# A decoder layer on eight cores: first Q product in float32 on the loaded arrays, products ordered by high and low halves, new instruction order

## What was changed

- WARM goes from 12 to 10. The first product nQ0 of the kernel is made in float32 from the loaded arrays (no split of x or wq is waited for), as 4 float32 products in place of 12 float32r products. The first K product puts its second half in another bank, and its first half is copied and released alone. Two loads that overwrite the staging places wait for nQ0.
- OUT, DOWN, XQ, XOUT and FFN do all products that need only the high half of their changing operand first, then wait for the low half and do the rest (the same products, another order).
- SIM is made by halves of the head pairs (both token tiles for pairs 0 and 1, then both for 2 and 3), each half with the XQ half that it needs, instead of by token tiles.
- For the last sequence: the last FFN block is gated by token halves; the low halves of blocks 4 and 5 are made by VectorE, not by GpSimd; the last 1/std is made by a Sqrt on ScalarE and a reciprocal on VectorE, not by GpSimd, with a first Sqrt called earlier.
- The written order of every engine changes in many places; among them, in turn t4, VectorE makes the masks before the low half of the normed x, and the last DOWN products finish tile 0 before tile 1.

```diff
-WARM = 12
+WARM = 10
+            def high_first(outs, left, right, ks, terms, side, low_is_ready, first=True, last=True):
+                for low in range(2):
+                    if low:
+                        low_is_ready()
+                    part = [term for term in terms if term[side] == low]
+                    for n, o in enumerate(outs):
+                        for k in ks:
+                            for m, (i, j) in enumerate(part):
+                                ins = pe.matmul(o, left[n](k)[i], right(k)[j], ...)
+                return ins
+                def unsplit_projection(name):
+                    (n,) = NEEDS[name]
+                    pe.wait_ge(xT_loaded.sem, xT_loaded.at(0, 1))
+                    pe.wait_ge(staged[n].sem, staged[n].at(0, 1))
+                    two, weight = halves_view(emptied(name)[:, :]), weights[n][2]
+                    for i in range(2):
+                        for k in range(KD):
+                            ins = pe.matmul(two[:, i, :], weight[:, k, i * P:(i + 1) * P], xT_in[:, k, :],
+                                            start=k == 0, stop=k == KD - 1)
+                    ins.then_inc(gen_full, 1)
# nK0 of the first sequence
+                                o = z_ps[:, 0:S] if i and name == "nK0" else two[:, i, :]
...
+                                if i == 0 and name == "nK0":
+                                    ins.then_inc(first_keys.sem, 1)
# XQ (OUT, DOWN, XOUT and FFN in the same way)
-                        pe.wait_ge(nx_low.sem, nx_low.at(r, 1))
-                        for i in range(2):
-                            m = slice((2 * c + i) * P, (2 * c + i + 1) * P)
-                            ins = project(two[:, i, :], tile_of(xwq_s, m), tile_of(NX_s, whole), KD)
+                        pe.wait_ge(nx_high.sem, nx_high.at(r, 1))
+                        lefts = [tile_of(xwq_s, slice((2 * c + i) * P, (2 * c + i + 1) * P)) for i in range(2)]
+                        ins = high_first([two[:, i, :] for i in range(2)], lefts, tile_of(NX_s, whole), range(KD),
+                                         ((0, 0), (1, 0), (0, 1)), 1, lambda: pe.wait_ge(nx_low.sem, nx_low.at(r, 1)))
# SIM
-                        inputs(it, "oXQ0", "oXQ1")
...
+                        inputs(it, f"oXQ{c}")
+                        for t in range(T):
+                            for n in range(2):
+                                p = 2 * c + n
# ScalarE
+                    if name == "nK0" and b < 0:
+                        act.wait_ge(first_keys.sem, first_keys.at(0, 1))
+                        copy(KT[:, 0, :], halves_view(ps[:, :])[:, 0, :]).then_inc(first_keys_out.sem, 1)
+                        act.wait_ge(gen_full, it.full(name))
+                        copy(KT[:, 1, :], z_ps[:, 0:S]).then_inc(read_out, 1)
+                        return
+                def first_root():
+                    act.activation(root[:, T:T + 1], eps[:, :], ACT.Sqrt)
+                def root_3(half):
+                    act.wait_ge(moments3.sem, moments3.at(f, half + 1))
+                    act.activation(root[:, half:half + 1], moments[:, 2, half, 1:2], ACT.Sqrt, bias=eps[:, :])\
+                        .then_inc(root_ready.sem, 1)
# VectorE
+                def gated_low(m):
+                    for t, cols in enumerate((slice(0, P), slice(P, S)) if last_gate(f, m) else (slice(0, S),)):
+                        dve.wait_ge(h_high.sem, h_high.at(f, m + 1 + t))
+                        dve.tensor_tensor(H_s[1][:, m, cols], G_of(f, m)[:, cols], H_s[0][:, m, cols].bitcast(F32),
+                                          ALU.subtract).then_inc(h_low_by_vector.sem, 1)
# y, by half
+                        dve.wait_ge(root_ready.sem, root_ready.at(0, half + 1))
+                        dve.reciprocal(rstd[:, 2, half:half + 1], root[:, half:half + 1]).then_inc(inverted.sem, 1)
# the order of VectorE in turn t4
-            t4.x1()
+            t4.masks()
             t4.nx_low_out()
-            t4.masks()
             t4.fill("fXOUT")
             t4.moments_2()
+            t4.x1()
             t4.x2()
# the end of TensorE's order
+                t5.begin("fDOWN0", 2, low)
                 t5.begin("fDOWN1", 2, low)
-                t5.begin("fDOWN0", 2, low)
-                t5.more("fDOWN1", 4, low)
                 t5.more("fDOWN0", 4, low)
                 t5.more("fDOWN0", 5, low)
                 t5.fill("fDOWN0", low)
+                t5.more("fDOWN1", 4, low)
                 t5.more("fDOWN1", 5, low)
                 t5.fill("fDOWN1", low)
```

More of the change, by code:

```diff
@@ L296, in decoder_layer @@
         minus_half = sb("minus_half", [P, 2, T])
+        eps = sb("eps", [P, 1])
+        root = sb("root", [P, T + 1])
         low_top = sb("low_top", [P, 3])
@@ L431, in decoder_layer @@
         h_low = signal("h_low", KH)
+        h_low_by_vector = signal("h_low_by_vector", 0)
+        half_gated = signal("half_gated", 0)
+        first_keys = signal("first_keys", 0)
+        first_keys_out = signal("first_keys_out", 0)
+        root_ready = signal("root_ready", 0)
+        inverted = signal("inverted", 0)
         stats3 = signal("stats3", 1)
@@ L497, in half_done, with by_pool, last_gate @@
             return done.sem, done.at(batch, t if pool_has(batch, 0) else t + 1)
+        def by_pool(batch):
+            return KH - 2 if batch == B - 1 else KH
+        def last_gate(batch, c):
+            return batch == B - 1 and c == KH - 1
         def token_halves(batch):
@@ L510, in _, with first_product @@
         def _(sp):
+            def first_product():
+                sp.wait_ge(gen_full, turns[-1].full("nQ0"))
             def load_xT(b):
+                if b == 1:
+                    first_product()
                 sp.wait_ge(xT_high.sem, xT_high.at(b, 0))
@@ L589, in project @@
                 return ins
+            def high_first(outs, left, right, ks, terms, side, low_is_ready, first=True, last=True):
[6 more added lines that the diff above has]
+                            for m, (i, j) in enumerate(part):
+                                ins = pe.matmul(o, left[n](k)[i], right(k)[j],
+                                                start=first and not (low or n) and k == ks[0] and m == 0,
+                                                stop=last and low == 1 and n == len(outs) - 1 and k == ks[-1]
+                                                and m == len(part) - 1)
+                return ins
             def tile_of(parts, cols):
@@ L602, in emptied @@
                     if bank >= BANKS and value == 0:
-                        pe.wait_ge(s_masked.sem, after(MASKED, *((B - 1, i, h) for i in range(NP) for h in range(2))))
+                        held = [(i, h) for i in range(NP) for h in range(2)
+                                if bank - BANKS in (PLACES[t][i % 2][h][0] for t in range(T))]
+                        pe.wait_ge(s_masked.sem, after(MASKED, *((B - 1, i, h) for i, h in held)))
                     if value:
@@ L628, in long_product, with low_halves @@
                     if name[1:4] == "OUT":
[L629 to L633, removed]
+                        pe.wait_ge(z_high.sem, z_high.at(r, until // 2))
+                        return high_first([ps[:, 0:D]], [tile_of(Z_s, tokens)], tile_of(wo_s, whole), range(done, until),
+                                          ((0, 0), (0, 1), (1, 0)), 0,
+                                          lambda: pe.wait_ge(z_low.sem, z_low.at(r, until // 2)),
+                                          done == 0, until == NP)
+                    own = c if f == B - 1 and until == KH else 0
+                    def low_halves():
+                        pe.wait_ge(h_low.sem, h_low.at(f, min(until, by_pool(f))))
+                        if until > by_pool(f):
+                            pe.wait_ge(h_low_by_vector.sem, h_low_by_vector.at(0, until - by_pool(f) + own))
+                    pe.wait_ge(h_high.sem, h_high.at(f, until + own))
+                    return high_first([ps[:, 0:D]], [tile_of(H_s, tokens)], tile_of(wd_s, whole), range(done, until),
+                                      ((0, 0), (0, 1), (1, 0)) if low else ((0, 0), (1, 0)), 0, low_halves,
+                                      done == 0, until == KH)
+                def unsplit_projection(name):
[8 more added lines that the diff above has]
+                    ins.then_inc(gen_full, 1)
                 def begin(name, until, low=True):
@@ L650, in fill @@
                     kind, c = name[1:], int(name[-1]) if name[-1].isdigit() else 0
+                    if name == "nQ0" and b < 0:
+                        unsplit_projection(name)
+                        return
                     if kind[0] in "QK" and b + (name[0] == "n") <= 0:
@@ L726, in fill @@
                     elif kind[:4] == "XOUT":
-                        for t in halves_of(f, c):
-                            inputs(before, f"oXPV{t}")
```

(263 more changed lines are left out.)

473 lines of the change are left out of this document (222 added, 251 removed), and 74 rows, old and new, of tables (EXPS, GEN_ITEMS, MASKED).

## The program it belongs to

```python
# x: (32, 256, 256) f32; 16 heads of 64 in 8 groups; context (32, 77, 256)
q = einsum('bsd,dhe->bshe', x, W_Q); k = einsum('bsd,dge->bsge', x, W_K); v = einsum('bsd,dge->bsge', x, W_V)
probs = softmax(where(causal_mask, -1e6, q k / 8))
x = layernorm(x + (probs v) W_out + b_out)
# cross attention: 8 heads; each token attends to its first 5 allowed context rows
xn = layer_norm(x, ln_w, ln_b)
sim = (xn Wq * 64**-0.5) . (context Wk) + pad_bias      # "SIM"
x = layernorm(x + (softmax(sim) * valid (context Wv)) Wout)
# feed-forward, hidden 768, int8-valued weights times 1/127
h = silu(x wg') * (x wu')
x = layernorm(x + h wd')
```

## The kernel as it stood

| | |
|---|---|
| time, median of 3 | 263.36 us (262.79 to 267.8) |
| the profiled execution's own time | 263.0 us |
| its span (slowest core; all cores 259.2 to 261.2) | 261.2 us |
| TensorE busy | 244.3 us (94%) |
| VectorE busy | 210.9 us (81%) |
| ScalarE busy | 183.8 us (70%) |
| GpSimd busy | 51.4 us (20%) |
| granted TensorE clock by core | 0.991 to 0.997 |

### One profiled run, no edit

One profiled execution on the slowest core, in us unless ns is written; L12 is line 12 of the kernel. 1 busy time (PEld: TensorE's weight loads), 2 busy tenths in 40 slices (PEclk: granted clock), 3 DMA queues, 4 the chain that ended last, 5 costly groups with the idle time before them and its releaser, 6 DMA issues.

```text
span 261.2 us, 6139 instructions; the slowest of 8 cores (259.2 to 261.2 us)
## 1 busy us (share of the span) xinstructions
PE 244.3 (94%) x2098; PEld 220.0 (84%) x2098; DVE 210.9 (81%) x733; ACT 183.8 (70%) x525; POOL 51.4 (20%) x81
## 2 busy tenths in 40 slices
PE   8899989989999999999899999899999998799880
PEld 8888778979789898998788898798999988699870
DVE  3387986697689999988999999977769957977763
ACT  3699999989799998916879988913775071473340
POOL 1000010044210000306000311113530121345262
PEclk9999999999999999999999999999999999999996
DMA  6985335000105100001000000002100010000011
GB/s 155 307 253 171 118 112 148 7 5 0 60 3 129 52 1 3 0 3 53 3 0 4 0 0 4 0 3 66 31 1 3 1 42 0 0 3 1 3 43 43
DMA packets 5648, 11.93 MB, mean 46 GB/s; under 512 B 752, under 2 KB 1904, under 8 KB 5616
## 3 DMA queue, kind: packets, MB, share of 16 engines
q1 hardware_dynamic: 5616, 11.51, 14.8%
HBM read 10.46 MB, written 1.05 MB: 44 GB/s over the span
## 4 chain that ended last, share of the span: by engine, by line
PE 69%; DVE 18%; issue 5%; ACT 4%; POOL 3%; POOLq 0%; DVEq 0%; ACTq 0%
PE gen L582 26%; PE s_ps L582 7%; PE s_ps L769 7%; PE z_ps L816 5%; DVE SM L1756 3%; PE pt_ps L793 3%; DVE SM L1770 3%; PE gen L668 2%; PE gen L710 2%; PE pt_ps L835 2%; PE pt_ps L798 2%; PE z_ps L818 2%; PE pt_ps L794 2%; DVE low_top L1573 2%; DVE rows L1601 1%
## 5 line engine op out<-in xcount | busy, mean ns | idle before, releaser
L1181 ACT ACTIVATE SM<-SM,least 128x128 f32<-128x128 f32 (+1 forms) x128 | 56.7, 451 | 0.6 <-DVE least L1756 0.5
L1756 DVE CUSTOM_DVE_ANT_0 SM<-s_ps,causal 128x128 f32<-128x128 f32 (+1 forms) x128 | 38.3, 353 | 11.1 <-PE pt_ps L798 5.1
L1770 DVE TENSOR_SCALAR SM<-SM,total 128x256 f32<-128x256 f32 (+1 forms) x128 | 34.0, 329 | 1.1
L1086 ACT ACTIVATE PT<-pt_ps 128x512 f32<-128x512 f32 (+1 forms) x64 | 28.6, 485 | 2.4 <-PE z_ps L818 1.4
L769 PE MATMUL s_ps<-KT,QT 64*128 64x256 f32 (+1 forms) x256 | 25.3, 337 | 1.4 <-DVE least L1756 0.8
L1181 ACT ACTIVATION_READ_ACCUMULATOR SM<-SM,least 128x1 f32 x128 | 25.2, 196 | 0.0
L2154 POOL TENSOR_TENSOR H_lo<-gated,H_hi 128x256 fp32r<-128x256 f32 x18 | 13.3, 744 | 48.0 <-ACT H_hi L1086 47.9
L769 PEld LDWEIGHTS s_ps<-KT,QT 64*128 64x128 f32 x256 | 18.3, 187 | 4.7 <-issue 2.6
L816 PE MATMUL z_ps<-PT,Vt 128*64 128x256 f32 x128 | 21.0, 397 | 1.2 <-DVE Z_lo L1779 1.2
L2203 POOL TENSOR_TENSOR xTs_lo<-xT_in,xTs_hi 128x512 fp32r<-128x512 f32 x3 | 3.8, 1278 | 72.5 <-ACT xTs_hi L1086 72.5
L793 PE MATMUL pt_ps<-ident,SM 128*128 128x128 f32 x64 | 16.6, 286 | 0.2 <-DVE SM L1770 0.2
(11 more groups left out here) (294 smaller groups left out, 818.5 us busy)
## 6 DMA issues: line engine op xcount, KB each, us to landing
xT_in<-in_xT SPq DMA_DIRECT2D x4, 256.0 KB, 4.7
x_in<-in_x SPq DMA_DIRECT2D x4, 256.0 KB, 3.4
out<-rows SPq DMA_DIRECT2D x3, 256.0 KB, 2.0
SX<-in_wq SPq DMA_DIRECT2D x1, 512.0 KB, 7.3
rows<-in_wv SPq DMA_DIRECT2D x1, 512.0 KB, 9.0
xwk<-in_xwkv SPq DMA_DIRECT2D x1, 512.0 KB, 9.9
QX<-in_xwkv SPq DMA_DIRECT2D x1, 512.0 KB, 7.5
QP<-in_xwq SPq DMA_DIRECT2D x1, 512.0 KB, 5.7
```

The source lines that it names most:

```text
L1086: return act.activation(o, i, ACT.Copy)
L1181: ins = act.activation(part, part, ACT.Exp, scale=-1.0, bias=least[:, i % 4, n:n + 1], accum_out=total[:, i % 4, n:n + 1])
L1756: ins = dve.tensor_tensor_reduce(SM[:, i % 4, at:at + keys], s_ps[bank][:, col:col + keys], causal[:, S - keys:S], -SCALE, -3 * NEG, ALU.a ...
L1770: ins = dve.tensor_scalar(part, part, total[:, i % 4, n:n + 1], None, ALU.mult)
```

## Forecast, written ahead of the run

TensorE, busy 94% of the span, bounds the middle; ends and waits give 1.2 + 1.7 + 0.7 + 0.8 + 0.6 = 5.0 us. Less 0.7 for collisions: 263.4 - 4.3 = 259.1 us, range 255.8 to 262.3.

## Timing with the edit

Run time went down by 1.5%.

The changed kernel took 258.94 us (median of 4 runs) against 263.08 us before (4 runs). The ratio is 0.985, with a 95% interval of 0.983 to 0.986: 4.1 us faster. One changed run (279.18 us) and one run before (267.8 us) fell in a slower state of the chip; without them the medians are 258.93 and 262.79 us, 3.9 us apart.

The account below looks back on a forecast made before the run.

Parts of the forecast that it names:

- Its frame: Middle of the kernel: TensorE is busy 94% of the span and keeps its products, so gains come from ends and waits.
- The masks: Last norms, 210 to 225 us: masks moved into a VectorE wait ahead of the normed x's low half save 1.7 us.
- The start: Up to the first scores: shorter warm-up, float32 Q product and half K copy bring scores at about 8.9 us; 1.2 counted.
- The end: Last block and last norm: halved tiles on VectorE and a root on ScalarE save about 0.4 us each, 0.8 together.
- The low halves: XQ starting on the high half saves 0.7 us; shorter waits for low halves in the middle perhaps 0.6.
- The rival: ScalarE: two Sqrt table loads, 1.28 us each, with fuller VectorE tail and TensorE waits: 264.5 us; over 2% slower: 0.03.

## Afterwards

### Why the prediction was right, and where a step was not

The prediction said 259.1 us, and 258.9 us was measured. Its frame held: TensorE's work stays (244 us busy both times), and its idle time shrinks. That the number came so close is luck. Of the 5.0 us that it added up, its terms measured about 2.6 us; the rest of the 4.1 us came from two places that it did not count.

**What caused the gain.** Idle time of TensorE up to its last product fell from 11.2 to 7.1 us on one core, and the time was won at the ends, above all in the last 50 us. From the first scores to the low half of the normed x of the last sequence the kernel takes as long as before (204.95 us against 205.01, medians of 8 cores). Behind that point came four gains:

- The swap of two steps of VectorE, the masks ahead of that low half: the main single cause. With the swap undone the kernel took 260.58 us, 1.6 us more, and the stretch up to the last low half of the second norm took 28.17 us instead of 26.39, as long as before (28.13).
- Products that start on the high half of their operand, in the last feed-forward: with each low half waited for first, the stretch from there to the last product took 10.61 us instead of 9.92.
- The new last stage: with the old one this stretch took 10.64 us instead of 9.92, and that to the last norm 2.84 instead of 2.34.
- The written order of the last steps: with all other means put back, the stretch behind the last product took 2.83 us, against 3.30 before. Finishing the output of tile 0 before tile 1 is the likely step, but it was not tried alone.

In the long stretch ahead of that point the new order and the high halves first belong together. High halves first in the old order changed nothing (ratio 1.001, 0.999 to 1.003), and the changed kernel with each low half waited for ahead of its first product took 267.6 us, 8.6 more, 5.2 of it before that point. The new order calls the output projections so soon behind their operands that it lives on the overlap. Together they are no faster there than the old order.

**The masks: right.** The prediction read 1.7 us between the end of the low half and the residual sum and counted all of it, since VectorE had an idle wait just ahead. Measured 1.6 us by the medians and 1.8 in the traces.

**The start: right in kind, twice too large.** It counted 1.2 us, from first scores at 8.9 us instead of 10.4. The step that failed is the one that let the K product start when Q was done, at about 7.5 us. The split of the K weights waits for their load, which landed at 5.1 to 7.6 us depending on the core; on the slowest core TensorE idled 1.5 us for it and the first scores came at 10.2 us. On a core where it landed at 6.35 us the chain ran as forecast, with first scores at 8.89. With the old start put back the kernel took 259.6 us, so the new one is worth 0.7 by the medians. Time is taken on the slowest core, which in this execution was the one with the latest load.

**The end: 0.8 counted, 0.3 left.** The chain to the last norm did get 1.04 us shorter (the old last stage put back: 244.60 us from first scores to last norm, against 243.56), a little more than the prediction said. It left out the store: with both halves ready 1.06 us apart instead of 1.49, the time from the last norm to the end grew from 2.72 to 3.40 us. Why the closer stores take longer was not found out. Net 0.3 us, not told from zero.

**The low halves: nothing where they were counted.** The prediction took 0.7 us because the query projection of the cross attention starts on the high half, and 0.6 for waits in the middle. With the masks put back the changed kernel reaches the last low half of the second norm as late as the kernel before, so neither term shows. What the high halves first did save is 0.7 us in the last feed-forward.

**The sum.** By the medians of the launches the swap, the start and the last stage bring 1.6 + 0.7 + 0.3 = 2.6 us, and 1.5 of the 4.1 are left. The two pieces at the end that the prediction did not count, 0.7 for the high halves in the last feed-forward and 0.5 for the order behind the last product, make up most of it. The parts were each measured against the whole change and need not add. Which of the many other moved steps, or the scores of the cross attention by head pairs, help or hurt stays open.

**The rival: seen, and small.** It feared two further table loads on ScalarE. There were three, 1.28 us each, at 212.0, 221.9 and 249.2 us. The last ended 0.9 us before the first Sqrt of the tail had its input, and the second was over before its activation could start. The first held up the normed x: with the old last stage, which needs no Sqrt, its high half started 0.8 us and the residual sum 0.3 us earlier. So one load cost about 0.3 us, and the change gained all the same.

### What to carry to other kernels

When one engine is busy 95% of the time, list its idle gaps one by one and ask for each what stands ahead of the thing it waits for on the other engine: a step that nobody needs yet, just behind a long idle wait, is worth nearly its full duration when it moves into that wait (1.6 us here for two swapped lines, 1.84 us of masks). Judge a relaxed wait and an order together: the relaxed wait was worth nothing in the old order and 8.6 us in the new one. At the start and the end, follow the chain through the loads and the store before counting what faster arithmetic there will bring. Cut the traces of all experiments at the same few points of the program: a part that the time of the launch can't tell from nothing can stand out in its own stretch.

### What was not expected of the hardware

- Gaps can cost a second time: with the low half waited for ahead of each product and TensorE busy 2.8 to 3.0 of 4 us, three of eight cores of one execution were granted 0.57 of the clock in the next 4 us and took about 1.4 us longer than their neighbours, while the others, equally gapped, stayed at 1.00.
- A delay at the start is kept almost in full: core 5 of the changed kernel began its scores 1.27 us ahead of core 0 and ended the last norm 1.12 us ahead, some 244 us later.
- Two 128 KB stores issued 1.06 us apart instead of 1.49 ended 3.4 us after the last norm instead of 2.7 (medians of 8 cores; the changed kernel and the one with the old last stage). The cause is open.
- A table load on ScalarE ran at once, ahead of the wait of the Sqrt that needs it: it ended at 250.44 us, and the Sqrt's input came at 251.38.
